# ScalarE's updates and scalings ahead of the middle parts, and layer-norm factors made inside the long attention

**Trace summary.** One profiled execution on the slowest core, in us unless ns is written; L12 is line 12 of the kernel. 1 busy time (PEld: TensorE's weight loads), 2 busy tenths in 40 slices (PEclk: granted clock), 3 DMA queues, 4 the chain that ended last, 5 costly groups with the idle time before them and its releaser, 6 DMA issues. The chain is left out here.

```text
span 1100.3 us, 22037 instructions
## 1 busy us (share of the span) xinstructions
PE 852.8 (78%) x6765; PEld 656.3 (60%) x6765; DVE 799.3 (73%) x2464; ACT 428.2 (39%) x802; POOL 441.4 (40%) x502
## 2 busy tenths in 40 slices
PE   5876656459999956789999999687666644999990
PEld 3444445349999924466666666354444543999990
DVE  6589999625556687788888887568999972555564
ACT  4543432212222255745555556474343221222220
POOL 2000677745554512433333334100057773555451
PEclk9788787679999977889999999797977666999996
DMA  9699011023323142722121110000001102332226
GB/s 199 93 249 253 23 38 54 21 59 92 105 68 80 53 153 72 216 61 61 60 59 51 48 57 24 2 0 1 1 23 38 46 17 54 93 88 73 70 68 229
DMA packets 116882, 83.95 MB, mean 76 GB/s; under 512 B 18286, under 2 KB 106070, under 8 KB 115280
## 3 DMA queue, kind: packets, MB, share of 16 engines
q1 hardware_dynamic: 104736, 66.35, 24.2%
q0 software_dynamic: 9216, 12.40, 3.5%
q10 hardware_dynamic: 2864, 4.40, 1.1%
HBM read 42.74 MB, written 46.73 MB: 81 GB/s over the span
## 5 line engine op out<-in xcount | busy, mean ns | idle before, releaser
L762 POOL DMA_INDIRECT queue<-Z,put_at x128 | 168.6, 1317 | 269.6 <-issue 142.8
L1020 POOL DMA_INDIRECT answers<-prodQ,answer_at x160 | 156.0, 975 | 164.0 <-DVE prodQ L993 117.5
L952 ACT ACTIVATE prodQ<-pair 128x1024 f32<-128x1024 f32 x80 | 81.9, 1023 | 253.0 <-PE pair L914 253.0
L914 PE MATMUL pair<-prodQ 128*128 128x256 f32 x640 | 155.2, 386 | 2.8 <-DVE prodQ L961 2.8
L1193 DVE TENSOR_REDUCE kT<-bank 128x3 f32<-128x384 f32 x256 | 134.9, 552 | 29.5 <-PE bank L1185 21.6
L924 PE MATMUL bank<-prodQ 128*128 128x128 f32 x1280 | 155.7, 275 | 0.0
L924 PEld LDWEIGHTS bank<-prodQ 128*128 128x128 f32 x1280 | 149.2, 192 | 0.1
L961 DVE TENSOR_SCALAR prodQ<-bank,lnp 128x256 f32<-128x256 f32 x80 | 43.5, 544 | 130.2 <-PE bank L903 130.2
L1541 POOL TENSOR_SCALAR_AFFINE_SELECT prodV<-prodV 128x512 f32<-128x512 f32 x128 | 81.5, 637 | 141.0 <-ACT prodV L1666 140.8
L914 PEld LDWEIGHTS pair<-prodQ 128*128 128x128 f32 x640 | 117.7, 194 | 17.3 <-DVE prodQ L961 2.1
L1666 ACT ACTIVATE prodV<-pair 128x768 f32<-128x768 f32 x128 | 103.4, 810 | 56.1 <-PE pair L1568 55.6
(11 more groups left out here) (228 smaller groups left out, 1710.2 us busy)
## 6 DMA issues: line engine op xcount, KB each, us to landing
queue<-blank SPq DMA_DIRECT2D x2, 5280.0 KB, 36.7
prodQ<-queue SPq DMA_DIRECT2D x80, 132.0 KB, 2.5
answers<-blank SPq DMA_DIRECT2D x2, 4096.0 KB, 29.9
prodQ<-in_L_ffn_moe_w_dram SPq DMA_DIRECT2D x32, 256.0 KB, 3.1
prodQ<-q_parts SPq DMA_DIRECT2D x33, 128.0 KB
V<-answers SPq DMA_DIRECT2D x16, 256.0 KB, 6.9
prodQ<-k_parts SPq DMA_DIRECT2D x22, 128.0 KB
answers<-prodQ,answer_at POOLq DMA_INDIRECT x160, 2.2
```

The lines of the kernel that those rows point to most:

```text
L762: pool.indirect_dma_start(queue, bass.IndirectOffsetOnAxis(ap=put_at[:, j, k:k + 1], axis=0), Z2[:, j, :], None, bounds_check=E * CAP - 1, ...
L914: ins = pe.matmul(st_ps[b][:, :, :].rearrange("p a c -> p (a c)")[:, f * CH:(f + 1) * CH], w1s[u][:, f * P:(f + 1) * P], xeT[b], start=Tru ...
L952: act.activation(hidden[q % 2].rearrange("p a b -> p (a b)"), st_ps[q % 2][:, :, :].rearrange("p a c -> p (a c)"), ACT.Gelu).then_inc(h_re ...
L1020: pool.indirect_dma_start(answers, bass.IndirectOffsetOnAxis(ap=answer_at[q % NCH][:, a:a + 1], axis=0), ye[q % 2][:, a * D:(a + 1) * D], ...
```

**Starting point.**

| what | before |
|---|---|
| median of three runs | 1100.94 us |
| profiled execution / its span | 1102.07 / 1100.3 us |
| TensorE busy / VectorE / ScalarE / GpSimd, share of the span | 78% / 73% / 39% / 40% |
| 421 to 429 us (projection stage): TensorE busy, granted clock | 1.17 of 8.00 us, 0.50 |
| 435 to 453 us (same stage, later groups): TensorE busy, clock | 16.16 of 18.00 us, 1.00 |
| 703.3 to 708.1 us (start of the second half): TensorE busy, clock | 0.00 of 4.80 us, 0.50 |
| 708.1 to 714.8 us: TensorE busy, clock | 6.69 of 6.70 us, 0.53 |
| 714.8 to 737 us (its loop): TensorE busy, clock | 20.83 of 22.20 us, 1.00 |

**Reference program.**

```
F(h): h1 = h + attention(ln1(h)) @ proj.T        # 16 heads of 8, 8 KV heads, over S=16 positions of 256 columns
      p  = softmax(ln2(h1) @ router); 2 of 8 experts a token, capacity 1.25
      return h1 + sum_e p_e * (gelu(x_e @ w1_e) @ w2_e)
A(y): z = LN(y) * w + b;  q, k, v = z @ wq, z @ wk, z @ wv   # 16 heads of 8
      return y + causal_softmax(q k^T / sqrt(8)) v @ wo      # 16 sequences of 256
```

**Patch.** In the projection stage ScalarE takes both high parts, both updates, the scaling of group 2, the middle parts of group 0, the scaling of group 3 and the middle parts of group 1, in that order. At the end of the long attention VectorE makes variances of tiles 0 to 27 between the last two normalisations, and their inverse square roots and shifts after the last. The second half begins with two normalised groups, and makes the factors of the last four tiles in its loop, at group 2.

```diff
-        def norm_factors(chain, a, b, double):
-            dve, n = chain.engine, 2 if double else 1
+        def norm_variances(chain, a, b, double):
+            dve = chain.engine
...
             chain(*step)
+
+        def norm_factors(chain, a, b, double):
+            n = 2 if double else 1
+            norm_variances(chain, a, b, double)
             inverse_sqrt(chain, factors[:, 0:n, a:b], variances[:, 0:n, a:b], newton[:, 0:n, a:b])
...
+        EARLY = NT - 2 * HALVES
...
                     if half == 0:
                         chain(statistics_of(0))
                         chain(statistics_of(1))
-                    factors_of(0, 8 if half else 16)
+                        factors_of(0, 16)
                     normalise(0, 0)
                     normalise(1, 1)
-                    if half:
-                        factors_of(8, NT)
                     for n in range(G):
                         if n + 2 < G:
                             normalise(n + 2, n % 2)
...
+                        if half and n == 2:
+                            factors_of(EARLY, NT)
                         keep_k(n, n % 2)
...
-                        act.wait_ge(coef, 1 if n < (2 if half else 4) else 2)
+                        if half == 0:
+                            act.wait_ge(coef, 1 if n < 4 else 2)
+                        elif 4 * n + 4 > EARLY:
+                            act.wait_ge(coef, 1)
                         keep_qv(n, n % 2)
...
                     scale(0)
                     scale(1)
-                    for n in range(2):
-                        high_parts(n)
-                        mid_parts(n)
-                        update(n)
+                    high_parts(0)
+                    high_parts(1)
+                    update(0)
+                    update(1)
                     scale(2)
+                    mid_parts(0)
+                    scale(3)
+                    mid_parts(1)
                     for n in range(2, G):
                         high_parts(n)
-                        if n + 1 < G:
+                        if 3 <= n < G - 1:
                             scale(n + 1)
                         mid_parts(n)
                     for n in range(2, G):
                         update(n)
...
+                    early = Chain(dve, early_own)
                     normalise(at, 2, 1)
+                    norm_variances(early, 0, EARLY, True)
                     normalise(at, 3, 1)
+                    inverse_sqrt(early, factors[:, :, 0:EARLY], variances[:, :, 0:EARLY], newton[:, :, 0:EARLY])
+                    dve.scalar_tensor_tensor(tiny[1][:, 0:EARLY], mean[:, 0:EARLY], -1.0, r0[:, 0:EARLY],
+                                             ALU.mult, ALU.mult)
                     add(at, 2)
```

More of the change, by code:

```diff
@@ L454, in _ @@
                             factors_of(16, NT)
+                        if half and n == 2:
+                            factors_of(EARLY, NT)
                         keep_k(n, n % 2)
                     dve.tensor_tensor(rho[:, :], variances[:, 1, :], r01[:, :], ALU.mult).then_inc(coef, 1)
-                    dve.wait_ge(coef, 3)
+                    dve.wait_ge(coef, 3 - half)
                     dve.tensor_tensor(rho[:, :], rho[:, :], r0[:, :], ALU.mult).then_inc(coef, 1)
-                    dve.wait_ge(coef, 4)
+                    dve.wait_ge(coef, 4 - half)
                     dve.wait_ge(v_copied, done(G - 1))
@@ L1459, in maxima_at @@
                 return [(of, h), (of, h + 1)] if exists(of) else []
-            counted = sm("counted")
+            counted, early_own = sm("counted"), sm("early_own")
             m_in = [sm(f"m_in{u}") for u in range(3)]
```

**Forecast.** TensorE was taken to stand idle behind other engines' program order; 5.5 us in the projection stage plus 1.3 us at the second half's start gave 6.8 us less, 1094.1 us, between 1091.0 and 1097.5.

**After the run.** New time over old: 0.9927, so faster.

The changed kernel took 1093.01 us (median of 4 runs, 1089.84 to 1094.52) against 1101.1 us (1099.69 to 1101.7) of the kernel before, run beside it. The ratio is 0.9927 with a 95% interval of 0.9911 to 0.9944, which is 6.2 to 9.8 us. The profiled execution took 1094.52 us, its span is 1092.8 us; it is the longest of the four.

The account below looks back on a forecast made before the run.

Parts of the forecast that it names:

- The update work fills ScalarE's wait: Projection stage: ScalarE's 4.54 us idle takes work ahead of group 2's scaling; high parts, both updates and scaling end about 422.6.
- Group 2's matmuls 5.5 us earlier: Projection stage: group 2's matmuls start at 423.4 us instead of 428.94, limited by the turning of group 3.
- That gain should reach the attention whole: Projection stage from group 3 on: order unchanged, groups follow at 3.8 us, so the 5.5 us should reach the attention.
- The first send lands just in time: Projection stage: the first send of parts begins 2 us later and should land just before its buffers are wanted again.
- The second half starts 3.6 us earlier: Second half's start: without eight tiles' factors (703.35 to 706.95 us), for which TensorE waits, it starts 3.6 us earlier.
- 0.7 us lost at the attention's end: Attention's end: VectorE's last addition, at 700.80 after 1.90 us of idle, moves by about 0.7 us.
- the 2.5 us of the forecast: Attention's end: the inverse roots for 28 tiles take some 2.5 us after the last normalisation.
- 1.6 us of stall in the loop: Second half's loop: the last four tiles' factors, some 3.5 us, stall TensorE about 1.6 us once.
- The sum: Whole kernel: 5.5 us from the projection stage plus 1.3 us from the second half, 6.8 us, giving 1094.1 us.
- The clock as the way to a slower kernel: Second half's loop: the stall returns TensorE to 0.5 clock, 20.8 us more, some 1115 us; chance of slower 0.05.

**Why the time fell by 8 us, and where the prediction's steps held.**

The forecast was 1094.1 us, between 1091.0 and 1097.5 us; measured were 1093.01 us. The main cause is ScalarE's new order in the projection stage: with that order alone the kernel took 1094.11 us against 1100.49 us, by the ratio of the runs 6.3 us less (4.3 to 8.4). The moved factors alone brought 2.9 us (1.8 to 4.0).

- **The update work fills ScalarE's wait.** ScalarE idled 4.54 us for VectorE's remainders, with two updates of 1.63 us and the middle parts still ahead of the scaling that TensorE waited for. This step held. With the updates alone moved, the stage from its first turning to the attention's first maxima fell from 43.52 to 39.84 us; the whole order brought it to 38.68 us in the changed kernel's profile and to 37.31 us in another profile of the same order (of the kernel that differs only in where the second half makes its last four tiles' factors), so the updates are three fifths to three quarters of it and the scalings put ahead of the middle parts are the rest.
- **Group 2's matmuls 5.5 us earlier.** They came 7.42 us earlier by the clock of the trace (428.94 to 421.52 us); 1.07 us of that was there before the change acts, so 6.35 us. The term was too small by 0.85 us. The forecast put the turning of group 3 at half clock, 1.1 us; after a shorter idle time (2.16 us instead of 3.12) it ran at full clock, in 0.66 us, which is 0.45 us of the difference.
- **"That gain should reach the attention whole."** This is the step that failed: the stage ended 4.84 us earlier, not 6.35. With the middle parts of groups 0 and 1 close together, GpSimd's low parts run without a break (4.49 us), and VectorE's normalisation of group 4, which takes 1.1 us alone, took 4.29 us beside them. TensorE waited 2.73 us and then ran group 3's first matmuls at half clock. Of the 1.51 us lost, 0.55 lies between groups 2 and 3 (6.41 us instead of 5.86, although group 2's matmuls ran at half clock before), where that wait is, and 0.96 between groups 3 and 4 (4.69 us instead of 3.73), where ScalarE waited 1.47 us for group 3's matmuls. The forecast followed ScalarE's, VectorE's and TensorE's orders and did not ask what GpSimd's work would do to VectorE. The loss hangs on the place of the half clock as well: in the other profile of the same order the half clock fell on group 2, filled the wait for the normalisation (4.42 us there), and the gain did reach the end whole (group 2 6.07 us earlier, the stage 6.21 us shorter). With group 4 normalised earlier, ahead of GpSimd's work, the half clock fell on group 2 too, the stage took 37.98 us and the time stayed at 1092.78 us. How much the slow normalisation costs by itself stays open.
- **The first send lands just in time.** It held: in the changed kernel the high parts of group 3 waited 1.47 us for TensorE and not for a transfer. With group 4 normalised earlier the margin was used up, and group 5's high parts waited 1.11 us for a transfer.
- **The second half starts 3.6 us earlier.** It held: the first turning follows the attention's last addition after 3.77 us instead of 7.31, 3.54 us less.
- **0.7 us lost at the attention's end.** It was 1.22 us: from the last normalisation to the last addition 3.58 us instead of 2.36. The chain took the 2.5 us of the forecast (694.43 to 697.01 us is 2.58), but it began 1.00 us behind that normalisation's start, 0.53 us after VectorE had finished it. The variances, to which the forecast gave no cost, hold the last normalisation itself up by a further 0.19 us.
- **1.6 us of stall in the loop.** It was 1.06 us, one step of 4.06 us among steps of 3.00. With these factors at group 0 of the loop every step was 3.00 us.
- **The sum.** The forecast had 5.5 + 1.3 = 6.8 us. The trace has 4.84 + 1.55 = 6.4 us in the stretches that the change touches, less the 0.19 us by which the variances hold up the last normalisation: 6.2 us, with 1.36 us in the second half. That 1.3 was forecast there is luck: of its terms 0.7 was too small by 0.7 us and 1.6 too large by 0.5, and 0.34 us came from the clock, which returned earlier (6.40 us from the first to the third turning instead of 6.74). The timed 8.0 us (6.2 to 9.8) just holds that sum. The single profile has a further 1.1 us before the change acts and 1.1 us behind the loop, less 0.9 us in the attention; the first is chance, since that code is the same, and the others weren't traced to the change beyond those 0.19 us. So 1.8 us of the timed gain has no place in the stretches that the change touches.
- **The clock as the way to a slower kernel.** It didn't happen: the stall of 0.89 us in the loop left TensorE at full clock (the four matmuls of a turning in 0.65 us behind it, 0.60 elsewhere).

In its section "SBUF: two separate sides" the page "SBUF — State Buffer" of the Trainium skill calls the port pair that VectorE and GpSimd share an exclusive lock, which a VectorE operation in a two-port mode, or one with two inputs in SBUF, and a GpSimd operation hold for a whole instruction while the other waits. The sizes in the changed kernel's trace fit that: the tiles of that normalisation took up to 1.22 us each beside GpSimd instructions of 1.15 us, and 0.34 us alone. No run here shows in which mode they ran.

**What to carry to other kernels.**

Where an engine with a fixed program waits for another while it still has independent work further down, the order of its instructions is worth reading as a queue: list what stands ahead of the instruction that the bottleneck waits for, and fill the wait with the work that nobody waits for. Then follow the engines that the new order releases, including the one that was idle: here GpSimd's work moved together and slowed VectorE, and in the changed kernel's profile 1.5 us of the 6.35 us didn't reach the end of the stage. A chain of small operations put into a wait has to be measured against the wait and against the point at which it can start.

**What the runs showed of the hardware.**

The half clock of TensorE doesn't come at the same place in two runs of the same code. The distance from the first to the third turning of the second half, which is nearly all matmul work, was 6.74 us before, 6.40 us in the changed kernel and 5.59 to 6.37 us in the profiles of the five other kernels. In the projection stage one and the same order took 38.7 us in two profiles and 37.3 us in a third, and the slower ones had the higher granted clock over the 10 us that matter (0.83 against 0.69). In the slower ones the half clock fell on group 3's matmuls, for which ScalarE waited 1.5 us; in the faster one it fell on group 2's, during the wait for VectorE.

The page "TensorE: Matmul & The Clock Gate" of the Trainium skill says, in "Part 1: The HAM clock gate", that the number of matmuls at the low clock varies from run to run of one kernel. The runs here agree: the same code that follows the same 7.34 us of idle time reached the third turning after 6.74 us in one profile and after 5.82 us in another.
